# A four-layer graph network: the later layers' weights in other buffers and split later, and all places of the order set anew

**Trace summary.** How to read it: one execution, slowest core, us unless ns; L and a number is a source line. 1 busy time by engine, 2 the same in 40 slices (tenths; PEclk the granted TensorE clock), 3 DMA queues, 4 the chain that set the end, 5 groups by cost and what they waited for, 6 DMA issues and landing times.

```text
span 1825.9 us, 54807 instructions
## 1 busy us (share of the span) xinstructions
PE 1719.1 (94%) x23501; PEld 1326.7 (73%) x23564; DVE 1474.1 (81%) x3008; ACT 1215.8 (67%) x1894; POOL 1265.2 (69%) x903
## 2 busy tenths in 40 slices
PE   5999998899999999889999999989999999998996
PEld 4677776787777777677877777767777777767774
DVE  3899877777799977777789997777778998777775
ACT  2567774468777776456877777536777777754675
POOL 3553799288965399738985449945897546993688
PEclk8999999999999999999999999999999999999999
DMA  5100010101211000001221001010112100101001
GB/s 155 61 13 19 19 31 19 35 28 51 63 50 31 19 25 26 30 19 31 60 65 53 20 13 31 20 47 8 48 53 60 48 14 25 31 14 41 13 31 36
DMA packets 67733, 66.46 MB, mean 36 GB/s; under 512 B 6050, under 2 KB 67492, under 8 KB 67492
## 3 DMA queue, kind: packets, MB, share of 16 engines
q1 hardware_dynamic: 66388, 62.16, 11.3%
q10 hardware_dynamic: 1104, 0.79, 0.1%
HBM read 54.54 MB, written 8.39 MB: 34 GB/s over the span
## 4 chain that ended last, share of the span: by engine, by line
PE 78%; DVE 14%; ACT 4%; issue 2%; SPq 1%; DMA 1%; DVEq 0%; POOLq 0%; POOL 0%; ACTq 0%
PE gx L609 23%; PE od L747 17%; PE sc L714 17%; PE gx L760 6%; PE gx L796 3%; PE sc L708 3%; PE gx L634 3%; PE sc L720 3%; DVE negm L972 2%; PE gx L727 2%; DVE qk L950 1%; DVE ring L999 1%; DVE lg L1043 1%; DVE negm L975 1%; DVE xs L1061 1%
## 5 line engine op out<-in xcount | busy, mean ns | idle before, releaser
L594 POOL TENSOR_TENSOR ring<-ring,adj_c 128x1024 f32<-128x1024 f32 x256 | 607.0, 2395 | 91.3 <-ACT ring L863 46.3
L714 PE MATMUL sc<-qk 32*128 32x256 f32 x9216 | 411.0, 294 | 14.9 <-ACT ring L863 4.5
L714 PEld LDWEIGHTS sc<-qk 32*128 32x128 f32 x9216 | 321.1, 184 | 105.5 <-issue 65.6
L850 ACT ACTIVATE aside<-sc 128x1024 f32<-128x1024 f32 x192 | 196.9, 1026 | 206.9 <-PE sc L714 157.7
L865 ACT ACTIVATE ring<-sc 128x1024 f32<-128x1024 f32 x256 | 248.4, 1022 | 31.3 <-PE sc L720 30.8
L747 PE MATMUL od<-ring,vf 128*32 128x256 f32 x3072 | 243.7, 389 | 0.0
L747 PE MATMUL od<-ring,ones_r 128*32 128x256 f32 x3072 | 237.1, 380 | 0.0
L569 POOL TENSOR_TENSOR xs<-xs,bo 128x512 f32<-128x512 f32 x96 | 130.1, 1356 | 111.3 <-DVE xt_lo L942 91.3
L972 DVE TENSOR_REDUCE parts<-sc 128x4 f32<-128x1024 f32 x128 | 156.1, 1220 | 43.0 <-PE sc L714 42.1
L942 DVE TENSOR_TENSOR xt_lo<-gx,xt_hi 128x512 fp32r<-128x512 f32 x128 | 88.2, 689 | 117.7 <-ACT xt_hi L824 117.6
L999 DVE TENSOR_TENSOR ring<-ring,adj_c 128x1024 f32<-128x1024 f32 x128 | 169.2, 1363 | 0.0
(11 more groups left out here) (146 smaller groups left out, 4475.3 us busy)
## 6 DMA issues: line engine op xcount, KB each, us to landing
adj_c<-in_adj_t SPq DMA_DIRECT2D x96, 256.0 KB, 2.9
adj_r<-in_adj SPq DMA_DIRECT2D x64, 256.0 KB, 2.9
xs<-in_x SPq DMA_DIRECT2D x32, 256.0 KB, 2.8
out<-xs SPq DMA_DIRECT2D x32, 256.0 KB, 2.1
wo<-in_w_o SPq DMA_DIRECT2D x2, 256.0 KB
ring<-in_w_q ACTq DMA_DIRECT2D x1, 256.0 KB, 4.0
ring<-in_w_k ACTq DMA_DIRECT2D x1, 256.0 KB, 5.4
ring<-in_w_v ACTq DMA_DIRECT2D x1, 256.0 KB, 5.7
```

The lines of the kernel that those rows point to most:

```text
L594: pool.tensor_tensor(part, part, adj_c[i.mi % 3][:, t, :].unsqueeze(1).to_broadcast([P, G, N]), ALU.mult).then_inc(weighted, 1)
L714: mm = pe.matmul(sc[:, g, t * N:(t + 1) * N], buf[rows, a, c, t * P:(t + 1) * P], buf[rows, b, c, :], start=(n == 0 and not masked), stop= ...
L850: act.activation(aside[:], sc[:, 0:2, :], ACT.Copy).then_inc(set_aside, 1)
```

**Starting point.**

| what | value |
|---|---|
| median of three runs | 1828.85 us |
| the profiled execution | 1827.72 us, span 1825.9 us |
| TensorE (PE) busy | 1719.1 us, 94% |
| VectorE (DVE) busy | 1474.1 us, 81% |
| GpSimd (POOL) busy | 1265.2 us, 69% |
| ScalarE (ACT) busy | 1215.8 us, 67% |
| chain that ended last | PE 78%, DVE 14%, ACT 4%, issue 2% |
| mean DMA | 36 GB/s |

**Computes.**

```python
# layer 0: masked attention, 8 heads of 32, out projection, residual, layer norm
q, k, v = proj(Wq, bq), proj(Wk, bk), proj(Wv, bv)
scores = where(adj + eye > 0, q @ k.T / sqrt(32), -inf)
x = layer_norm(x + softmax(scores) @ v @ Wo.T + bo) * gamma + beta
# layer 1: attention with gate terms and log(adj), residual
scores = Q @ K.T / sqrt(32) + a[:, :, None] + c[:, None, :] + b_g + log(adj + 1e-9)
x = softmax(scores) @ V + x
# layer 2: graph attention, one head
fp = x @ W_fc + b_fc
logits = fp @ w_q + (fp @ w_k).T + (1 - adj) * -1e9
x = softmax(leaky_relu(logits)) @ fp + x
# layer 3: as layer 0, with log(clip(adj, 1e-8)) added to the scores
```

**Change tried.** The raw weights of layers 1 to 3 go into `fp` and `lg` (buffers of layer 2) instead of `ring` (the buffer of the exponentials), `lg` and `xs`. They are split at places 13 to 26.2 instead of 1.55 to 7.55, so ScalarE's first exponentials wait for three splits and not for ten. SyncE issues the loads of the first eight items ahead of the later weights. The spread of the bias rows moves from the split of weight 3 to behind item 0's k correction. GpSimd sets the constants of the row and pick tiles at item 0's PC stage instead of at the very start, and TensorE and VectorE no longer wait for all constants there. All places of all plans and the pitches of the items are different numbers.

```diff
+SPLIT_AT = (None, -0.06, -0.05, 13, 15.2, 17.4, 19.6, 21.8, 24, 26.2)
...
 MHA_PLAN0 = {
-    "T": {PE: [-1.435], ACTE: [-1.788], DVE: [-2.502]},
-    "Q": {PE: [0.621], ACTE: [-0.282], DVE: [0.175]},
+    "T": {PE: [-1.562], ACTE: [-1.176], DVE: [-1.204]},
+    "Q": {PE: [-0.038], ACTE: [0.46], DVE: [0.182]},
...
-PITCH = {0: (4, 4), 1: (4, 4), 2: (4.75, 4.75), 3: (4, 4)}
+PITCH = {0: (4.05, 4.05), 1: (4, 4), 2: (4.3, 4.15), 3: (4.05, 4.15)}
...
-            at.append((-0.05 if n < 3 else 1.55 + (n - 3), 0, n, engine, "I", items[0]))
+            at.append((SPLIT_AT[n], 0, n, engine, "I", items[0]))
...
-        staged |= {n: lg[j][:, 0:516].rearrange("p (c d) -> p c d", c=C) for j, n in enumerate(WEIGHTS[5:-1])}
-        staged[WEIGHTS[-1]] = xs[:, GROUP - 1]
...
+        staged |= {n: fp[j][:] for j, n in enumerate(WEIGHTS[3:7])}
+        staged |= {n: lg[j][:, 0:512].rearrange("p (c d) -> p c d", c=C) for j, n in enumerate(WEIGHTS[7:])}
...
+            sp.dma_start(xs[:, 1], x_all[items_l0[1].batch]).then_inc(x_loaded[1], 16)
             for dst, src in fold_plain:
                 sp.dma_start(dst, src).then_inc(w_fold, 16)
+            for i in items_l0[:GROUP]:
+                if i.k >= 2:
+                    sp.dma_start(xs[:, i.slot], x_all[i.batch]).then_inc(x_loaded[i.slot], 16)
...
+            for dst, src in plain:
+                sp.dma_start(dst, src).then_inc(w_plain, 16)
+            for n in range(3, len(WEIGHTS)):
+                load_weight(n)
...
                 elif s == "PC":
-                    if i.k == 1:
+                    if i.k == 0:
+                        rows_and_picks()
+                    if i.k == 5:
                         pool.wait_ge(w_plain, 16 * len(plain))
...
-            pe.wait_ge(consts_set, CONSTS)
             pe.wait_ge(ident_set, 1)
...
-                        act.wait_ge(w_lo_set, len(WEIGHTS))
+                        act.wait_ge(w_lo_set, 3)
...
-                    if c == 3:
-                        dve.wait_ge(w_fold, 16 * len(fold_plain))
-                        for l in LN_LAYERS:
-                            dve.tensor_copy(bv_rep[l], bv_col[l].unsqueeze(2).to_broadcast([P, C, P])).then_inc(rep_set, 1)
-                    if c == WEIGHTS.index("fc"):
-                        extend_fc()
                     split(c)
...
+                    if c == WEIGHTS.index("fc") - 1:
+                        extend_fc()
...
+                    if s == "P" and i.k == 0:
+                        dve.wait_ge(w_fold, 16 * len(fold_plain))
+                        for l in LN_LAYERS:
+                            dve.tensor_copy(bv_rep[l], bv_col[l].unsqueeze(2).to_broadcast([P, C, P])).then_inc(rep_set, 1)
```

More of the change, by code:

```diff
@@ L36 @@
 WIDER = ("v1", "fc")
+SPLIT_AT = (None, -0.06, -0.05, 13, 15.2, 17.4, 19.6, 21.8, 24, 26.2)
 PE, ACTE, DVE, POOL, SP = "pe", "act", "dve", "pool", "sp"
 MHA_PLAN0 = {
-    "T": {PE: [-1.435], ACTE: [-1.788], DVE: [-2.502]},
-    "Q": {PE: [0.621], ACTE: [-0.282], DVE: [0.175]},
[L46 to L58, removed]
+    "T": {PE: [-1.562], ACTE: [-1.176], DVE: [-1.204]},
+    "Q": {PE: [-0.038], ACTE: [0.46], DVE: [0.182]},
+    "P": {PE: [0.688], ACTE: [1.152], DVE: [0.715]},
+    "V": {PE: [1.552], ACTE: [2.243], DVE: [-42.319]},
@@ L59 @@
+    "S": {PE: [3.655, 4.993], ACTE: [3.642, 5.326], DVE: [3.349, 4.899]},
+    "U": {DVE: [6.758]},
+    "M": {PE: [7.999], ACTE: [8.122]},
+    "E": {PE: [8.471, 10.264], ACTE: [9.231, 10.43], POOL: [-10.253, -7.641], DVE: [9.897, 11.991]},
+    "A": {PE: [11.82, 12.538, 13.37, 14.505]},
+    "N": {DVE: [13.285, 15.507]},
+    "F": {PE: [19.363]},
+    "XB": {POOL: [-18.932]},
+    "H": {DVE: [18.546]},
+    "LC": {SP: [-28.21]},
+    "PC": {POOL: [-16.179]},
 }
 MHA_PLAN1 = {
-    "O": {POOL: [-13.829]},
@@ L62 @@
[L62 to L76, removed]
+    "O": {POOL: [-17.333]},
+    "T": {PE: [-0.59], ACTE: [-1.134], DVE: [-1.225]},
+    "Q": {PE: [0.309], ACTE: [0.399], DVE: [-0.499]},
+    "P": {PE: [0.746], ACTE: [1.193], DVE: [0.704]},
+    "V": {PE: [1.458], ACTE: [2.237], DVE: [-33.086]},
+    "S": {PE: [4.006, 5.207], ACTE: [3.935, 5.296], DVE: [3.448, 4.706]},
+    "U": {DVE: [5.382]},
@@ L77 @@
+    "M": {PE: [8.094], ACTE: [8.105]},
+    "E": {PE: [10.093, 12.426], ACTE: [10.383, 12.636], POOL: [-8.561, -7.269], DVE: [11.505, 11.769]},
+    "A": {PE: [14.652, 14.701, 15.211, 16.59]},
+    "N": {DVE: [14.042, 16.123]},
+    "F": {PE: [18.323]},
+    "XB": {POOL: [-17.972]},
+    "H": {DVE: [17.152]},
+    "LC": {SP: [-13.381]},
+    "PC": {POOL: [-12.62]},
 }
 MHA_PLAN3 = {
-    "T": {PE: [-1.34], ACTE: [-1.791], DVE: [-2.279]},
-    "Q": {PE: [1], ACTE: [-0.352], DVE: [-0.562]},
-    "P": {PE: [1.976], ACTE: [1.77], DVE: [1.062]},
@@ L82 @@
[L82 to L93, removed]
+    "T": {PE: [-1.596], ACTE: [-1.566], DVE: [-1.816]},
@@ new lines @@
+    "Q": {PE: [-0.361], ACTE: [0.591], DVE: [-0.476]},
+    "P": {PE: [0.376], ACTE: [1.26], DVE: [0.145]},
+    "V": {PE: [5.181], ACTE: [6.252], DVE: [-59.367]},
+    "S": {PE: [3.598, 4.979], ACTE: [3.606, 5.611], DVE: [3.291, 5.015]},
+    "U": {DVE: [5.148]},
+    "M": {PE: [7.832], ACTE: [8.36]},
+    "E": {PE: [8.446, 9.9], ACTE: [9.155, 10.546], POOL: [-10.724, -9.902], DVE: [2.017, 3.516]},
+    "A": {PE: [11.479, 12.788, 15.43, 15.454]},
+    "N": {DVE: [13.805, 16.414]},
+    "F": {PE: [19.184]},
@@ L94 @@
+    "XB": {POOL: [-18.859]},
+    "H": {DVE: [18.787]},
+    "LC": {SP: [-30.327]},
+    "PC": {POOL: [-17.54]},
 }
 LN_PLAN0 = {
-    "B": {DVE: [18.234]},
-    "Z": {ACTE: [20.965]},
-    "Y": {DVE: [24.252], ACTE: [26.72], POOL: [10.682]},
+    "B": {DVE: [20.879]},
+    "Z": {ACTE: [25.542]},
+    "Y": {DVE: [25.215], ACTE: [27.853], POOL: [8.478]},
 }
 LN_PLAN3 = {
-    "B": {DVE: [18.264]},
-    "Z": {ACTE: [21.156]},
-    "Y": {DVE: [21.417], ACTE: [22.923], POOL: [2.052]},
+    "B": {DVE: [19.181]},
@@ L104 @@
+    "Z": {ACTE: [22.175]},
+    "Y": {DVE: [22.707], ACTE: [23.913], POOL: [4.742]},
 }
 FIRST_PLAN = {
-    "LX": {SP: [-31.037]},
-    "LR": {SP: [-37.348]},
-    "PR": {POOL: [-24.396]},
+    "LX": {SP: [-35.075]},
+    "LR": {SP: [-39.831]},
+    "PR": {POOL: [-21.186]},
 }
 LAST_PLAN = {
-    "OUT": {SP: [0.406]},
+    "OUT": {SP: [-4.314]},
 }
 GAT_PLAN = {
-    "T": {PE: [-1.152], ACTE: [-1.887], DVE: [-2.432]},
-    "G": {PE: [-0.062, 1.675], DVE: [-1.062, 1.963]},
-    "J": {ACTE: [3.153]},
@@ L117 @@
[L117 to L123, removed]
+    "T": {PE: [-1.841], ACTE: [-1.69], DVE: [-2.244]},
+    "G": {PE: [0.36, 0.434], DVE: [-0.306, -0.06]},
+    "J": {ACTE: [1.224]},
+    "K": {PE: [6.35]},
+    "L": {DVE: [5.52]},
+    "X": {ACTE: [7.104]},
+    "W": {PE: [10.718], ACTE: [10.668]},
+    "C": {DVE: [11.008], PE: [11.013]},
@@ L124 @@
+    "LR": {SP: [-15.632]},
+    "PR": {POOL: [-19.359]},
 }
-PITCH = {0: (4, 4), 1: (4, 4), 2: (4.75, 4.75), 3: (4, 4)}
+PITCH = {0: (4.05, 4.05), 1: (4, 4), 2: (4.3, 4.15), 3: (4.05, 4.15)}
 GAT_START, LAST_START = 24, 33.5
@@ L338, in gnn_stack @@
         bv_rep = {l: flat[:, 1024 + D * j:1024 + D * (j + 1)].rearrange("p (c n) -> p c n", c=C) for j, l in enumerate(LN_LAYERS)}
[L339 to L342, removed]
-        staged |= {n: lg[j][:, 0:516].rearrange("p (c d) -> p c d", c=C) for j, n in enumerate(WEIGHTS[5:-1])}
-        staged[WEIGHTS[-1]] = xs[:, GROUP - 1]
+        staged = {n: flat[:, 3328 + 516 * j:3328 + 516 * (j + 1)].rearrange("p (c d) -> p c d", c=C) for j, n in enumerate(WEIGHTS[:3])}
+        eye0 = flat[:, 3328 + 516 * 3:3328 + 516 * 3 + P]
+        staged |= {n: fp[j][:] for j, n in enumerate(WEIGHTS[3:7])}
+        staged |= {n: lg[j][:, 0:512].rearrange("p (c d) -> p c d", c=C) for j, n in enumerate(WEIGHTS[7:])}
+        w_qk2 = lg[0][:, 512:512 + 2 * D].rearrange("p (j d) -> p j d", j=2)
+        junk = lg[1][:, 512:512 + D]
         w_raw = [sem(f"w_raw{n}") for n in range(len(WEIGHTS))]
@@ L452, in _ @@
             sp.dma_start(adj_r[0][:], adj_all[rows_of[0].batch]).then_inc(adjr_loaded[0], 16)
+            sp.dma_start(xs[:, 1], x_all[items_l0[1].batch]).then_inc(x_loaded[1], 16)
             for dst, src in fold_plain:
                 sp.dma_start(dst, src).then_inc(w_fold, 16)
-            for s, i, c in order[SP]:
[L456 to L462, removed]
-                    sp.dma_start(xs[:, i.slot], x_all[i.batch]).then_inc(x_loaded[i.slot], 16)
-                    if i.k == 1:
[L465 to L477, removed]
-                    sp.dma_start(adj_r[i.ar % 3][:], adj_all[i.batch]).then_inc(adjr_loaded[i.ar % 3], 16)
[L479 to L485, removed]
@@ new lines, in _ @@
+            for i in items_l0[:GROUP]:
+                if i.k >= 2:
+                    sp.dma_start(xs[:, i.slot], x_all[i.batch]).then_inc(x_loaded[i.slot], 16)
+                if 0 < i.ar < 3:
+                    sp.dma_start(adj_r[i.ar][:], adj_all[rows_of[i.ar].batch]).then_inc(adjr_loaded[i.ar], 16)
+                if i.mi < 3:
```

(63 more changed lines are left out.)

**Outcome.** Run time went down by 1.4%.

The changed kernel takes 1804.47 us (median of four executions), the kernel before, run beside it, 1828.65 us: 24.2 us less. The ratio is 0.9861, with a 95% interval of 0.9841 to 0.9882. One of the four executions had a mean granted clock of 0.72 and took 2162.79 us; it is in the median and not in the ratio, and the other three took 1802.36, 1802.36 and 1806.58 us, so that for differences of a few us the ratios measure better than the medians.

The account below looks back on a forecast made before the run. The prediction took the kernel as bound by a chain of waits through single-purpose start-up work where the first item runs, afterwards by TensorE. Sum: 1828.9 - 7.3 - 3.9 + 1.5 - 1 = 1818 us, range 1806 to 1826.

Parts of the forecast that it names:

- the start: Up to about 46 us: TensorE idle of 7.3 and 3.9 us counted as gained, 1.5 us given back at places 13 to 26.
- The bias fold's wait, 7.3 us of idle: Ahead of the first scores: TensorE's wait for the spread bias tiles until 26.31 us goes, all 7.3 us counted as gained.
- The second stall, 3.9 us: Around 40 to 46 us: TensorE's idle ahead of L634, behind dot products and splits, goes; 3.9 us gained.
- 1.5 us given back by the late splits: At places 13 to 26, where VectorE is busy 253 of 295 us, splits and dot products come back, costing 1.5 us.
- The order of loads only has to keep up.: Loads issued on SyncE: their order was said only to have to keep up, with no term in the sum.
- The rest, 1 us with 6 either way: New places in all four layers, over 1,780 us: 1 us of gain counted, some 6 us either way.
- The early stretch of 45 to 340 us: TensorE idles 5.3% there, 3.1% later; at 3.1% this stretch would be 6.4 us shorter.

**Why the prediction was wrong.**

The forecast was 1818 us, 10.8 us less than before, with a range of 1806 to 1826. The measured time is 1804.5 us, 24.2 us less and 1.5 us outside the range. The direction was right and the gain more than twice the forecast. Both terms were too small: the start was counted as 7.3 + 3.9 - 1.5 = 9.7 us and the lead at the ninth item is 18.7 us; the new places behind it were counted as 1 us and brought 6.9. The step that failed most is the first: the stalls at the start were counted at their idle time alone.

The main cause of the outcome is the new order of the engines' instructions. With the new places alone, in the kernel before, the time was 1812.3 us, 15.9 us less; with everything but the new places it was 1822.6 us, 5.6 less. The two parts nearly add up to the 24.2 us. In order of time, the first scores come 14.4 us earlier and the third item 20.8 us; 2 us of that are given back by the ninth item, and 7 us are gained over the rest of the kernel.

What the late splits avoid is one wait: ScalarE standing in the split of layer 1's first weight until the transfer lands. With only the later splits put back to their early places, the changed kernel took 1821.9 us, 17.4 us more, and ScalarE waited 16.4 us there. The weight landed later in that run than in the kernel before (it was split at 29.71 instead of 23.93 us), as the items' loads went ahead of it. That is why these 17.4 us are more than the 7.8 us between the kernel with the new places alone and the changed one; with the weights' loads first, the late splits were worth 8.7 us.

Point by point:

- **The bias fold's wait, 7.3 us of idle, is gone.** Right: from the second item's transpose to the fold it is now 0.56 instead of 8.18 us. The prediction gave as the reason that the bias spread had moved in the program. That was not the only one that would do: with the new places alone the fold started at 15.45 us too, where VectorE's copy for the second item no longer stands ahead of the spread.
- **Missed: the clock behind the stall.** The fold was priced as unchanged work. It ran behind 7.34 us of idle at a granted clock of 0.50 and took 6.6 us; without the idle, at 1.00, it takes 3.3 us. That is 3.3 us, and there is a second stretch, at 0.62, behind the next stall. Such a stall of TensorE costs its own length and then part of what follows.
- **Missed: the k weight's rounding behind the copy of q.** Place -0.05 came behind ScalarE's q copy at -0.282 before; now the copy stands at 0.46. The k projection starts 3.0 us earlier. With that order alone put back the first scores came 2.7 us later and the last item 3.8 us. The diff showed these numbers; the prediction has no term for them.
- **The second stall, 3.9 us, is gone.** Right, but only its idle was counted. From the first scores to the third item's copy it took 48.90 - 32.88 = 16.0 us before and takes 28.08 - 18.49 = 9.6 us now, 6.4 us less. The 2.5 us beyond the idle fit the clock, which is 1.00 there and was 0.62 from 44 to 53 us before; no run put them to the test by themselves.
- **1.5 us given back by the late splits.** Right in kind, small in size: 2.8 us. The lead falls from 20.7 to 17.9 us between the maxima (L991, or L997 in the changed kernel) of the third item and those of the fourth. The timeline of the changed kernel shows the dot products on VectorE ahead of the masking, and TensorE's wait:

```profile
74.94 0.42 DVE L917 CUSTOM_DVE_ANT_0 lg<-fc_row,lg 128x256 f32<-128x256 f32 x1
...
75.49 2.36 DVE L1005 TENSOR_TENSOR ring<-ring,adj_c 128x1024 f32<-128x1024 f32 x2
...
79.57 0.41 PE L732 MATMUL gx<-ident_r,negp 128*128 128x128 f32 x2 [1.64 <-DVE xt_lo L943]
```

- **"The order of loads only has to keep up."** Wrong. With the weights loaded ahead of the items' x and transposed adjacencies again, TensorE waited 5.42 us for the third item's x and the kernel took 1807.8 us, 3.4 us more by the medians and 4.6 by the ratios. From 12 to 20 us the changed kernel's DMA share is 1.10, so the DMA engines are full there, and the order of the loads decides who waits.
- **The rest, 1 us with 6 either way.** At the edge of what was allowed: from the ninth to the last item the new kernel is 6.9 us shorter. By eight items each, from copy to copy: the stretch that ends at the first layer-2 item is 128.7 to 128.8 us long before and 127.0 to 127.5 after, so 5.7 us in four groups; the layer-2 stretch gives 2.4 us in all, layer 3 costs 1.9 us, and layer 0 of the later groups gives 0.7. Half-clock dips (see the last section) cost about 4.0 us in the layer-2 stretches before and 3.9 after, so they do not make the 2.4. The early stretch of 45 to 340 us, which the prediction named as the place for a gain, gave little of it: TensorE's idle time there fell from 15.6 to 295 - 281.15 = 13.9 us.

The next rows of the kernel before lead up to the largest repeated wait, TensorE's at 306.05; it stands four times (306, 748, 1192 and 1636 us), and so does a wait of 1.5 us ahead of L787:

```profile
302.30 2.38 DVE L1048 SCALAR_TENSOR_TENSOR lg<-lg 128x512 f32<-128x512 f32 x1
304.71 0.69 DVE L1053 TENSOR_REDUCE m<-lg 128x2 f32<-128x512 f32 x1
305.31 0.68 DVE L942 TENSOR_TENSOR xt_lo<-gx,xt_hi 128x512 fp32r<-128x512 f32 x1
```

```profile
306.05 0.39 PE L609 MATMUL gx<-wh_fc,xt_hi 128*128 128x258 f32 x1 [2.17 <-DVE xt_lo L942]
```

With the new places, in the kernel before or in the changed one, the first is gone and the second down to 0.7 us; with the old places both stand in either kernel. In their stead the new order has one of 1.4 us in each group:

```profile
267.63 0.62 PE L719 MATMUL sc<-qk 32*128 32x256 f32 x12 [1.41 <-DVE negm L978]
```

So in mid-kernel the new order exchanges waits of 2.2 + 1.5 us per group for one of 1.4, one of 0.7 and smaller ones. That these are the reason for the 7 us is argued from the traces; no run changed one of them alone. Which of the new places carries the 1.3 us per group ahead of layer 2 stays open as well.

The range failed because the only uncertainty that the prediction sized was that of the places, six microseconds either way, which nearly held. It sized none for the start, whose terms counted idle time at its face value and missed by 9 us.

**What to carry to other kernels.**

When engines run fixed orders, sort the two orders by hand around each long wait before pricing a change of places: here two pairs of numbers, the copy of q against the rounding of k and item 1's copy against the spread, decided 3 us (measured alone) and the fold's 7 us of idle (gone with the new places, but only with all of them at once). An engine must not stand in a wait for a transfer that is needed much later; moving that wait back was worth 17 us with the items' loads issued first and 9 us with the weights' first. And a long stall of TensorE is to be priced with the half-clock stretch behind it.

**What the runs showed of the hardware that was not expected.**

**Short stalls sometimes bring the half clock, sometimes not.** The same wait ahead of layer 2 left the granted clock at 1.00 in the first group of the kernel before and took it down in the other three. Windows of six microseconds of the kernel before (stretch, length, busy us of PE, PEld, DVE, ACT, POOL, granted clock, DMA share, rate):

```profile
304.00:310.00 6.00, 3.41 (x42) 2.14 (x42) 4.42 (x9) 1.29 (x5) 6.00 (x4) 1.00 0.05 18
748.00:754.00 6.00, 5.41 (x47) 3.32 (x48) 2.90 (x7) 0.53 (x3) 5.92 (x4) 0.72 0.00 0
```

With the old places in the changed kernel the first group's fell too, to 0.74 in the same six microseconds of its work, and its layer-2 stretch took 70.85 us from copy to copy instead of 68.84: 2.0 us more beside one dip. In the changed kernel the new wait of 1.4 us did it in two groups of four:

```profile
267.00:273.00 6.00, 5.37 (x72) 3.57 (x76) 2.89 (x7) 2.91 (x4) 6.00 (x4) 0.72 0.00 0
710.00:716.00 6.00, 5.67 (x102) 4.04 (x106) 3.97 (x11) 2.91 (x5) 6.00 (x4) 1.00 0.01 3
```

With the new places alone it did so in one group of four. Without a dip the layer-2 stretch took 68.84 us with the old places and 68.25 to 68.60 with the new ones in the five runs named here; with a dip it took 69.86 to 71.63. So differences of about 2 us between such kernels can be dips that fell one way or the other. With the early splits the profiled execution, at 1825.24 us, was the slowest of six (the fastest took 1819.72); three of its four layer-2 stretches had a dip, and its clock was 0.59 in 1168 to 1176 us.

**The same VectorE operation takes 0.69 or 2.4 us.** L1048 (the leaky step, one tensor read twice) by its line, engine, operation and duration min/median/max in the kernel before:

```profile
L1048 DVE SCALAR_TENSOR_TENSOR lg<-lg x32: 691/693/2403, 302.3 to 1685.7; 128x512 f32<-128x512 f32 x32
```

At 302.30 it took 2.38 us while GpSimd's multiplications of the exponentials ran (six of L594, from 297.06 for 14.50 us), and those 1.7 us more are, by an estimate from these rows, most of TensorE's 2.17 us of wait at 306.05. The profiles of the kernel before, the changed kernel, the old places and the new places alone hold 128 of these operations. The 16 that took 2.3 to 2.7 us are the ones that ran for 2 us or more beside these multiplications; every one with nothing on GpSimd took 0.69 us. The Trainium skill, GPSIMD Engine Reference, Specifications, has GpSimd's memory interfaces shared with VectorE, with contention for VectorE instructions that have two inputs in SBUF; the long cases here fit that, though no run took GpSimd's work away.
